# One loop over image pairs with deferred row factors, and TensorE's e product right behind the scores, in a Fourier, attention and mixture-of-experts kernel

## The diff under test

The scores, values, y and e stages become one loop over the pairs, with the e product of pair m-2 right behind the scores of pair m, then the turn of pair m-1, the values of pair m and the y product of pair m-1. The scan is done pair by pair, in two parts of 4 and 12 pairs, the first part's chain inside the loop before. x is no longer multiplied by its row factors; the factors, turned to one column per block, go into the values and into the scaling of a. The norms are done in five pieces of 4, 4, 4, 2 and 2 pairs, behind the pairs that they need; E is centred once instead of the e product's rows. In the first loop the relu is split between ScalarE and VectorE, and the row sums go out in four groups of 32 rows. Token turns for the feed-forward begin inside the loop, routing moves into the shared expert's loop, and the mask's turn goes from its chunk 8 to its last.

```diff
@@ GpSimd @@
+            for j in range(NJ):
+                token_low(j, es_done, el_done)
             pool.wait_ge(w1_in, 32)
+            values(0)
+            for m in range(NJ + 1):
+                if m + 1 < NJ:
+                    values(m + 1)
+                if m < NJ:
+                    token_low(m, as_done, al_done)
+                if m >= 1:
+                    y_low(m - 1)
+                if 3 <= m < 9:
+                    w1_part(m - 3)
             halve(Wr, Wrh, RS, (Wrl, slice(0, E), D))
...
@@ TensorE @@
-            pairs(turn_e, u_mm, u_sum)
...
-            pairs(scores, values)
...
-            in_turns(pe, NJ // 2, (turn_a, 1), (y_mm, 2), (e_mm, 3))
...
+            def scores(j):
+                pe.wait_ge(scanned, 2 * j + 2)
+                x = lambda nh, two, a, b: xa[:, nh, j * 384 + two * T + a:j * 384 + two * T + b]
+                for two in range(2):
                     for nh in range(2):
+                        mm = pe.matmul(ps[64 * two:64 * two + 64, 0, 0:T], x(nh, two, 0, SX), x(nh, two, 0, T),
+                                       start=nh == 0, stop=nh == 1)
+                mm.then_inc(si_done, 1)
+                for two in range(2):
                     for nh in range(2):
+                        mm = pe.matmul(ps[:, 1, 128 * two:128 * two + 128], x(nh, two, SX, T), x(nh, two, SX, T),
+                                       start=nh == 0, stop=nh == 1)
+                mm.then_inc(sx_done, 1)
...
+            for n in range(NJ + 2):
+                if n < NJ:
+                    turn_e(n)
+                if 1 <= n <= NJ:
+                    u_mm(n - 1)
+                if n >= 2:
+                    u_sum(n - 2)
+            turn_r(0)
+            for m in range(NJ + 2):
+                if m < NJ:
+                    scores(m)
+                if m >= 2:
+                    e_mm(m - 2)
+                if 1 <= m <= NJ:
+                    turn_a(m - 1)
+                if m < NJ:
+                    values(m)
+                if 1 <= m <= NJ:
+                    y_mm(m - 1)
+                if m == 1:
+                    turn_r(1)
+                if 11 <= m < 17:
+                    turn_h(m - 11)
+            for k in range(6, 9):
+                turn_h(k)
             pe.wait_ge(split, SPLIT_W)
...
@@ ScalarE @@
+            def y_high(j):
+                act.wait_ge(ym_done, 2 * j + 2)
+                if j >= 2:
+                    act.wait_ge(vo_done, j - 1)
+                act.activation(ysh[:, j % 2], ys[j % 2], ACT.Copy).then_inc(yh_done, 1)
...
+            for m in range(NJ + 6):
+                for p in ending(m, 1):
+                    root(cols(p), va_in, p + 1, va_root)
+                for p in ending(m, 3):
+                    root(cols(p), vw_in, p + 1, vw_root)
+                for p in ending(m, 5):
+                    root(cols(p), vh_in, p + 1, vh_root)
+                if m < NJ:
+                    act.wait_ge(av_done, m + 1)
+                    token_copy(m, tr2_done, as_done)
+                if 1 <= m <= NJ:
+                    y_high(m - 1)
+                if 2 <= m < NJ + 2:
+                    v_copy(m - 2)
+                for p in ending(m, 0):
+                    if p >= 1:
+                        act.wait_ge(va_in, p)
+                    square(sqA, eb, p, sqa_done)
+                for p in ending(m, 2):
+                    if p >= 1:
+                        act.wait_ge(vw_in, p)
+                    act.wait_ge(ve_done, PIECES[p][1])
+                    square(sqW, vb, p, sqw_done)
+                for p in ending(m, 4):
+                    act.wait_ge(hc_done, p + 1)
+                    square(sqH, eb, p, sqh_done)
+                for p in ending(m, 5):
+                    act.wait_ge(hn_done, p + 1)
+                    act.activation(ehl[:, cols(p), 0], eb[:, cols(p)], ACT.Copy).then_inc(hh_done, 1)
+                if 11 <= m < 17:
+                    h_turned(m - 11)
+                if m == 17:
+                    for k in range(6, 9):
+                        h_turned(k)
...
@@ VectorE @@
-            norm(vb, eb, tmp, 2)
-            for nh in range(2):
-                do(dve.tensor_tensor_scan(xa[:, nh], cB, xa[:, nh], 0.0, ALU.mult, ALU.add))
-            do(dve.tensor_tensor(xa[:, 1], xa[:, 1], rB, ALU.mult))
-            norm(eb, eb, tmp2, 3)
-            in_turns(dve, NJ // 2, (gate, 2), (a_turned, 1))
-            norm(vb, vb, tmp2, 4)
-            do(dve.tensor_tensor(h_all, h_all, vb, ALU.add))
-            norm(eb, h_all, tmp2, 5)
...
+            for n in range(NJ + 1):
+                if n == 9:
+                    chain(0)
+                if n < NJ:
+                    e_turned(n)
+                if n >= 1:
+                    u_relu(n - 1)
...
+            def r_turned(h):
+                j0, j1 = PARTS[h]
+                c = slice(3 * j0, 3 * j1)
+                dve.wait_ge(r_turns, h + 1)
+                do(dve.tensor_scalar(rT[:, c], ps[:, 4, 0:3 * (j1 - j0)], 1.0 / XS, None, ALU.mult))
+                signal(dve.tensor_tensor(vsc[:, c], vsc[:, c], rT[:, c], ALU.mult), vsc_done, h + 1)
+
+            def scan(j):
+                c = slice(j * 384, j * 384 + 384)
+                dve.wait_ge(c_in, 16 * (part_of(j) + 1))
+                for nh in range(2):
+                    dve.tensor_tensor_scan(xa[:, nh, c], cB[:, c], xa[:, nh, c], 0.0, ALU.mult, ALU.add).then_inc(scanned, 1)
+
+            def a_scaled(j):
+                dve.wait_ge(a_done, j + 1)
+                c, blocks = slice(3 * j, 3 * j + 3), ps[:, 2:4, :].rearrange("p k (h n) -> p (k h) n", h=2)[:, 0:3, 0:D]
+                dve.scalar_tensor_tensor(eb[:, c], blocks, AS, wide(rT[:, c]),
+                                         ALU.mult, ALU.mult).then_inc(av_done, 1)
+
+            def gate(j):
+                if j >= 2:
+                    dve.wait_ge(yl_done, j - 1)
+                for nh in range(2):
+                    dve.wait_ge(yc_done, 2 * j + nh + 1)
+                    dve.scalar_tensor_tensor(ys[j % 2][:, nh], ps[:, 5 + nh, 0:384], 0.0,
+                                             xa[:, nh, j * 384:j * 384 + 384], ALU.max, ALU.mult).then_inc(ym_done, 1)
+
+            def a_factor(p):
+                c = cols(p)
+                dve.wait_ge(va_root, p + 1)
+                rsqrt(c)
+                do(dve.scalar_tensor_tensor(qq[:, c], rst[:, c], 1.0 / AS, rT[:, c], ALU.mult, ALU.mult))
+                do(dve.scalar_tensor_tensor(qv[:, c], qq[:, c], 1.0 / D, qq[:, c], ALU.mult, ALU.mult))
+
+            def v_stats(p):
+                c = cols(p)
+                summed(p, sqW, sqw_done)
+                do(dve.tensor_tensor(nt[:, c], vs[:, c], qv[:, c], ALU.mult))
+                signal(dve.tensor_scalar(ve[:, c], nt[:, c], EPS, None, ALU.add), vw_in, p + 1)
+
+            def v_normed(p):
+                c = cols(p)
+                dve.wait_ge(vw_root, p + 1)
+                rsqrt(c)
+                do(dve.tensor_tensor(rst[:, c], rst[:, c], qq[:, c], ALU.mult))
+                do(dve.tensor_tensor(vb[:, c], vb[:, c], wide(rst[:, c]), ALU.mult))
+
+            def residual(p):
+                c = cols(p)
+                do(dve.tensor_tensor(h_all[:, c], h_all[:, c], vb[:, c], ALU.add))
+                signal(dve.tensor_tensor(eb[:, c], h_all[:, c], wide(mean[:, c]), ALU.subtract), hc_done, p + 1)
...
+            scan(0)
+            r_turned(0)
+            scan(1)
+            for m in range(NJ + 7):
+                if m < NJ:
+                    decay(m)
+                if 1 <= m <= NJ:
+                    a_turned(m - 1)
+                for p in ending(m, 1):
+                    a_stats(p)
+                for p in ending(m, 3):
+                    v_stats(p)
+                for p in ending(m, 4):
+                    residual(p)
+                for p in ending(m, 5):
+                    h_stats(p)
+                for p in ending(m, 6):
+                    h_low(p)
+                if m < NJ:
+                    a_scaled(m)
+                if 1 <= m <= NJ:
+                    gate(m - 1)
+                if m == 0:
+                    chain(1)
+                if m + 2 < NJ:
+                    scan(m + 2)
+                for p in ending(m, 1):
+                    a_factor(p)
+                for p in ending(m, 3):
+                    v_normed(p)
+                for p in ending(m, 5):
+                    h_normed(p)
+                if m == 1:
+                    r_turned(1)
...
@@ TensorE, shared feed-forward @@
                     up_shared(k + 1)
+                if k == 0:
+                    for n in range(9, NC):
+                        turn_h(n)
+                if k == 1:
+                    pe.wait_ge(e2T_late, 3)
+                    for n in range(NC):
+                        route(n)
                 down_shared(k)
-                if k == 8:
-                    pe.wait_ge(steps, STEP_M)
```

(158 more changed lines are left out.)

405 lines of the change are left out of this document (182 added, 223 removed).

## The program it belongs to

```python
def step(carry, v_prev):                  # scanned over the T tokens
    x_state, rho = carry
    x_t = 0.97 * x_state + relu(v_prev @ Dx.T)
    x_t = x_t / maximum(sum(abs(x_t), -1), 1e-12)
    a_star = einsum('bdn,bn->bd', rho, x_t)
    y_t = relu(_ln(a_star) @ Dy.T) * relu(x_t)
    v_star = _ln(y_t @ E.T)
    rho_t = 0.97 * rho + _ln(v_prev)[:, :, None] * x_t[:, None, :]
    return (x_t, rho_t), v_star

h = concatenate([fourier_layers(x), txt], axis=1)
h = h + attention(_layernorm(h))          # d = 64, n = 256
h = h + ffn(_layernorm(h))                # shared expert + 2 of 8 routed
```

## The kernel as it stood

| | |
|---|---|
| time, median of 3 | 1369.28 us (1364.49 to 1375.95) |
| profiled execution, own time | 1371.9 us |
| its span | 1370.1 us |
| TensorE matmul busy | 1040.1 us (76%) |
| VectorE busy | 842.0 us (61%) |
| ScalarE busy | 729.1 us (53%) |
| GpSimd busy | 373.6 us (27%) |
| mean granted TensorE clock | 0.877 |
| chain that ended last, by engine | PE 39%, DVE 25%, issue 21%, POOL 7%, ACT 4% |

### One profiled run, no edit

How to read it: one execution, slowest core, us unless ns; L and a number is a source line. 1 busy time by engine, 2 the same in 40 slices (tenths; PEclk the granted TensorE clock), 3 DMA queues, 4 the chain that set the end, 5 groups by cost and what they waited for, 6 DMA issues and landing times.

```text
span 1370.1 us, 35599 instructions
## 1 busy us (share of the span) xinstructions
PE 1040.1 (76%) x14403; PEld 687.5 (50%) x14403; DVE 842.0 (61%) x1378; ACT 729.1 (53%) x1403; POOL 373.6 (27%) x380
## 2 busy tenths in 40 slices
PE   4199799699799699798898565039947308999996
PEld 3066589666588566687665121026634203333332
DVE  2078899778899688898688344961144694122221
ACT  2066678766588666688666332012224216766663
POOL 3031062420163310444210210360006700223322
PEclk9599999999899999899999778557868658999998
DMA  7900021200211100213001200400000000523331
GB/s 165 53 7 2 2 97 36 75 2 2 86 30 41 54 3 2 95 25 87 3 3 30 51 0 37 184 0 0 0 0 1 0 0 1 94 64 73 88 74 28
DMA packets 44183, 54.71 MB, mean 40 GB/s; under 512 B 20912, under 2 KB 30096, under 8 KB 43536
## 3 DMA queue, kind: packets, MB, share of 16 engines
q1 hardware_dynamic: 37744, 45.52, 13.6%
q0 software_dynamic: 3392, 4.41, 2.6%
q10 hardware_dynamic: 2912, 2.81, 0.7%
HBM read 44.09 MB, written 1.82 MB: 34 GB/s over the span
## 4 chain that ended last, share of the span: by engine, by line
PE 39%; DVE 25%; issue 21%; POOL 7%; ACT 4%; SPq 2%; DMA 1%; POOLq 0%; DVEq 0%; ACTq 0%
PE ps L774 7%; PE ps L784 5%; DVE S L1352 4%; DVE v L1347 4%; DVE phase L1352 4%; PE ps L761 4%; PE ps L749 4%; PE ps L728 3%; PE ps L653 3%; PE ps L894 3%; PE ps L897 2%; DVE v L1570 2%; POOL v L566 2%; DVE st L1410 2%; PE ps L882 2%
## 5 line engine op out<-in xcount | busy, mean ns | idle before, releaser
L1410 DVE BATCH_NORM_STATS2 st<-v 128x6 f32<-128x512 f32 x256 | 163.2, 682 | 38.4 <-ACT v L1161 38.1
L1161 ACT ACTIVATE v<-ps,sm 128x512 f32<-128x512 f32 x192 | 116.1, 687 | 70.0 <-PE ps L784 69.9
L1304 ACT ACTIVATE v<-ps,XB 128x512 f32<-128x512 f32 x192 | 116.1, 689 | 69.0 <-PE ps L971 69.0
L653 PE MATMUL ps<-ident,v 128*128 128x128 f32 x768 | 126.4, 292 | 19.2 <-DVE v L1347 19.2
L1670 DVE SCALAR_TENSOR_TENSOR v<-ps,Yr,v 128x512 f32<-128x512 f32 x48 | 36.0, 751 | 166.7 <-PE ps L1002 140.6
L774 PE MATMUL ps<-v,lps 64*64 64x512 f32 (+1 forms) x1024 | 124.6, 601 | 1.9 <-ACT v L1161 1.9
L465 POOL COPY XB<-phase 128x512 f32<-128x512 f32 (+1 forms) x64 | 53.2, 865 | 214.2 <-PE ps L749 161.8
L784 PEld LDWEIGHTS ps<-iy,S 64*128 64x128 f16 x3072 | 85.9, 94 | 49.8 <-DVE S L1380 49.5
L971 PE MATMUL ps<-v 128*128 (+1 forms) x432 | 104.5, 383 | 0.5 <-DVE v L1616 0.5
L784 PE MATMUL ps<-iy,S 64*128 64x128 f16 x3072 | 96.9, 216 | 0.5
L653 PEld LDWEIGHTS ps<-ident,v 128*128 128x128 f32 x768 | 85.6, 146 | 22.5 <-DVE v L1347 22.3
(11 more groups left out here) (259 smaller groups left out, 2464.5 us busy)
## 6 DMA issues: line engine op xcount, KB each, us to landing
v<-masks SPq DMA_DIRECT2D x24, 512.0 KB, 8.1
phase<-in_fw SPq DMA_DIRECT2D x21, 384.0 KB, 4.3
W<-in_fw SPq DMA_DIRECT2D x16, 384.0 KB, 6.3
v<-norms SPq DMA_DIRECT2D x2, 3072.0 KB, 12.5
phase<-in_fw ACTq DMA_DIRECT2D x6, 384.0 KB, 4.9
Xr<-Yr SPq DMA_DIRECT2D x48, 36.0 KB, 2.2
Xr<-Yr POOLq DMA_DIRECT2D x48, 36.0 KB, 2.1
W<-in_w SPq DMA_DIRECT2D x2, 576.0 KB, 7.4
```

Of the source, the lines that this page charges most:

```text
L653: mm = pe.transpose(ps[:, TP[n % 4], 128 * j:128 * j + 128], src, ident[:, :])
L1161: act.activation(v[:, o:o + 512], ps[:, OP[c % 4], :], ACT.Identity, bias=bw if l > 0 else wb).then_inc(oe_done, 1)
L1304: act.activation(hid[:, e, 512 * fh:512 * fh + 512], ps[:, m % 4, :], ACT.Gelu, bias=B1[:, m:m + 1], scale=1.0 / WS).then_inc(gelu_done, 1)
L1410: dve.bn_stats(st[:, (g * 8 + c) * 6:(g * 8 + c) * 6 + 6], v[:, o:o + 512]).then_inc(bs_done, 1)
```

## Timing with the edit

Change in run time: -8.6%.

The changed kernel takes 1252.83 us (median of 4, 1248.64 to 1254.59) against 1369.74 us (median of 4) for the kernel before: ratio 0.914, 95% interval 0.9095 to 0.9186, so 117 us less. The predicted time was 1274 us, the range 1248 to 1306 us.

What follows compares the result with a forecast made beforehand. Five attention stages in a row, each bound by one engine or by hand-offs, take 274 us; one loop makes them 8 + 149 + 8 + 15 = 180. With first loop and mask, 1369 - 95 = 1274 us, range 1248 to 1306.

Steps and rivals of the forecast that it cites:

- The 68 us stage and the 18 us norm: VectorE stages around scores and values: all leaves the path except about 8 us, the first pair's scan and second chain part.
- one loop of 9.3 us a pair: Merged attention loop over 16 pairs: each period takes 9.3 us, 149 us in all, plus 8 to fill and drain.
- 8 + 149 + 8 = 165: Attention: 8 us of scan and chain left ahead, 149 us of loop, 8 us to fill and drain.
- 8.3 us of TensorE work: TensorE in the merged loop: 96.44 + 36.27 us of work before, 8.3 us a pair at granted clocks 0.78 and 0.81.
- VectorE has about 7 us a pair: VectorE in the merged loop: 148 us before, less multiply, one norm and small row operations; estimated 7 us a pair, in bursts.
- The ring from y product to e product: Through gate, high half and low half, about 3.5 us; TensorE waits up to 1 us where the clock is full.
- the cover: TensorE work hiding the hand-offs before the e product: only the scores, the larger part of 6.0 us a pair.
- the last 35 us norm: VectorE norms ending the attention, 35 us before: some 15 us stay behind the last pair.
- the mask costs 4: Mask now at the end of the shared feed-forward: costs about 4 us.
- The first loop gives 5: Loop before the attention, with the relu shared by two engines: gives some 5 us.
- The strongest way to the other side: In-order waits between four engines: period 15.5 us, loop 248 us, kernel 1373 us; slower by over 1% given 0.02.

## Looking back

### Why the prediction was right, and where it was off

The main cause of the 117 us: VectorE's stages no longer stand alone; part of their work runs under TensorE's, and part is not there any more. With chain and scans put ahead of the loop and statistics and norms behind it, the kernel took 1298.8 us, so 46 us of the gain are VectorE work that runs under TensorE's. That kernel is still 72 us faster than the one before. Its trace puts 28 us of that down to the stage of chain and scans (39.7 us against 68: no multiplication by row factors, which took 19.3 us, and no norm of 15.9), 18 us to the norm between the two loops, which is gone, 26 us to what was left of the two loops over pairs, and 8 to the first loop; a longer stage of statistics takes 5 back and the shared expert's stretch 4. These shares of the 72 us are read from the stages of two traces; no run put the multiplication, the norms, the first loop or the order of the scores' products back alone.

Behind the 26 us stands a cause that the prediction does not name. The 256 instructions of the scores kept TensorE busy for 68.4 us before, and for 39.7 in that kernel (43.4 in the changed one), by the traces because the 64-row products of a pair's two images now stand side by side and overlap: 0.88 us for eight instructions at 2.4 GHz, where four took 0.86. With that alone the 98 and 53 us of the two loops before would be some 122 (an estimate: 151 less 28.7), and the one loop of that kernel took 125.3. So little is left there for the merging of the loops.

- "The 68 us stage and the 18 us norm go off the path, in one loop of 9.3 us a pair": right. The period is 9.3 us, and chain, scans and loop take 163.5 us, predicted 8 + 149 + 8 = 165, against 237 before. That the period came out to the tenth is luck: it was put together from 8.3 us of TensorE work and up to 1 us of waiting, and it is 7.3 us of work and 2.0 of idle time. The work was taken from the kernel before, where the scores cost more; the two errors cancel.
- "VectorE has about 7 us a pair": right in size, 120.2 us in the loop for 16 pairs, 7.5 us each. It is below the period and still not free: without the statistics the loop was 20 us shorter, and with chain and scans put ahead of it the loop gave back 26 of the 42 us they then took. The work comes in bursts on an engine that works in order, and TensorE waited 13.7 us for masked scores, up to 4.9 us at once.
- "The ring from y product to e product makes TensorE wait up to 1 us a pair": too low. It waited 24.7 us in 14 waits, 1.8 us each. What was too large is the cover: the scores were taken as the larger part of 6.0 us a pair, and they take 2.7 (43.4 us for 16 pairs). The low half also took 2.13 us and not 1.64, but that is not the cause of the wait: with chain and scans ahead of the loop it took 1.64 again, and TensorE still waited 25.9 us. With the e product at the end of the period that wait fell to 3.4 us and the kernel took 1244.3 us, so the place right behind the scores is not a source of the gain; the ratios, 0.9095 (0.9069 to 0.9122) and 0.914 (0.9095 to 0.9186), say that it costs up to about 1%.
- "Of the last 35 us norm some 15 stay behind the last pair, and the mask costs 4": the step that was off, and nearly all of the 21 us between 1274 and 1253. The stretch from the last e product to the shared expert was not 35 but 57 us before, as casts, turns and routing came behind the norms. It is 7.5 us now, as the shared expert starts on the nine chunks that are ready; the last pieces, the routing and the mask show as 12.4 us in the shared expert's stretch (40.0 to 52.4). Of these the mask has 3, near the 4: the first routed sum begins 11.6 us behind the last product of the shared expert, against 8.8. Together 37 us less, where the sum had 16 less.
- "The first loop gives 5": 9.1 us. The stretch ahead of the attention was 3.7 us longer in this trace, which no run explains; it differed by up to 7 us between traces of the same code there.
- The strongest way to the other side, a period of 15.5 us because four engines wait for each other in order, did not come. But it is near: a form with two loops that put the next scan behind the scaling of a, and the next low half behind the gate's, took 1333.0 us; with both moved ahead it took 1259.7 us. That second form also shows that the merging of the two loops is worth little once VectorE's work lies under either: 7 us beside the changed kernel, 15 beside the one loop with the e product at the end of the period.

In the part of the loop where VectorE and GpSimd both read two operands from SBUF they hold each other up. The timeline of the changed kernel, VectorE and GpSimd around one low half (start us, us, engine, line):

```profile
883.46 0.93 DVE L1660 TENSOR_TENSOR_SCAN v<-v 128x384 f32<-128x384 f32 x1
883.69 2.12 POOL L570 TENSOR_TENSOR v<-v 128x768 f16<-128x768 f32 x1 [1.33 <-ACT v L1302]
884.30 0.20 DVE L1563 RECIPROCAL Xr<-Xr 128x12 f32<-128x12 f32 x1
884.54 1.31 DVE L1564 TENSOR_TENSOR Xr<-Xr 128x12 f32<-128x12 f32 x1
885.88 0.17 DVE L1565 TENSOR_TENSOR Xr<-Xr 128x12 f32<-128x12 f32 x1
```

A VectorE product of 12 elements a partition takes 1.31 us and ends when the GpSimd instruction ends (885.81); the next one of the same size takes 0.17 us. The low half, begun under a scan, takes 0.48 us more than alone. The Trainium skill, page "SBUF — State Buffer", section "Who interferes with whom", says that a VectorE instruction with two SBUF inputs contends with a GpSimd instruction that reads SBUF, and that the order of issue decides which one is held up. Both orders are in this trace. It is not only the two-input instructions: with the e product at the end of the period, a VectorE instruction of 12 elements with one tensor input took 1.50 us beside a low half, twice, and ended with it, where such an instruction else takes 0.17.

### What to carry to other kernels

Look first for stretches in which one engine works alone (here 68, 18 and 57 us of VectorE), and cut the work there into pieces that fit under another engine's loop; count such a stretch up to the next engine's first instruction, not up to the last norm. Work put under a loop is not free even if the engine's sum per period stays below the period: of 42 us of chain and scans the loop gave 26 back when they were taken out. In the in-order list of each engine, put what the next stage waits for ahead of what itself waits: that alone was worth 73 us between two forms of the same two loops. And before a gain is put down to merged loops, compare the busy time of the same instructions before and after: here the scores' products alone kept TensorE busy for 25 us less.

### What the runs showed of the hardware

- VectorE's two-input instructions and GpSimd's hold each other up: 12 elements took 1.31 us beside a GpSimd instruction and 0.17 alone; GpSimd's 768 elements took 2.13 us beside scans and 1.64 without. A one-input VectorE instruction of 12 elements was held up too, 1.50 us.
- Two groups of fp32 products with 64 output rows each, one for the lower and one for the upper 64, overlap on TensorE when they stand side by side: at 2.4 GHz eight instructions took 0.88 us, where four of one group took 0.86. No run changed this order alone.
- The scan costs about twice a product by the element: 12.97 us for 6144 elements in the kernel before (2.1 ns each), 3.36 us for a product of 3072 (1.1 ns). The Trainium skill, page "DVE: opcode table, instruction layouts, handler registers and perf-mode slots", section "6. Datapath and trigger behaviour", says that the built-in scan runs at half throughput; the trace agrees.
- TensorE's granted clock was 0.73 in the merged loop with VectorE's work in it, 0.83 with both parts of that work out, and 0.61 in the second of two loops, where TensorE was busy 43.92 of 87.5 us (all as shares of full speed). The scores' first eight instructions took 1.55 us in periods at the lower level (1.2 GHz) and 0.88 in those at the higher (2.4 GHz).
